# Two heads of a pair on separate row halves of the matrix array in a cross-attention layer

### What is the reference?

```python
x = x + xattn(layernorm(x), ctx, mask, ...)   # 128 queries, 2048 keys, 16 heads of 16
x = x + attn(layernorm(x), ...)
x = x + ffn(layernorm(x), ...)                # 8 experts, the best 2 of each token

def xattn(hidden_states, memory_tokens, memory_mask, norm_w, wq, wk, wv, wo, wg):
    x = rmsnorm(hidden_states, norm_w)
    q = (x @ wq.T).reshape(B, L, NH, HD)
    k = (memory_tokens @ wk.T).reshape(B, M, NH, HD)
    v = (memory_tokens @ wv.T).reshape(B, M, NH, HD)
    attn = jnp.einsum('blhd,bmhd->bhlm', q, k) * HD ** -0.5
    attn = jnp.where(memory_mask[:, None, None, :], attn, -jnp.inf)
    attn = jnp.nan_to_num(jax.nn.softmax(attn, axis=-1), nan=0.0)
    out = jnp.einsum('bhlm,bmhd->blhd', attn, v).reshape(B, L, C) @ wo.T
    return jax.nn.sigmoid(x @ wg.T) * out
```

### What does the change do?

Each head of a pair gets its own half of the array's rows: head 0 rows 0 to 63, head 1 rows 64 to 112, each with a mask row of its own. A piece is now 512 keys of both heads, in two matmuls that each use one half of the rows and write one bank each. The maximum of a pair is combined in one reduction instead of two. GpSimd writes all 113 constant rows of a stack before its loads, five in place of three, overwrite the others; so a stack's loads wait for GpSimd. The loads of `wo` and `wo2` (256 KB each) move to the start, that of `wqkv` (768 KB) ahead of stacks 2 and 3; all three stood between the lower and the upper stacks.

```diff
@@ -33,15 +33,16 @@
 PAIRS = NH // 2
-ROWS = 2 * HD * 3
-ONES_ROW, MASK_ROW = ROWS, ROWS + 1
-KROWS = ROWS + 2
+HALF_ROWS = 64
+ONES_ROW, MASK_ROWS = 0, (1, 112)
+HEAD_ROWS = 16
+KROWS = 113
+HEAD_K = (slice(0, HALF_ROWS), slice(HALF_ROWS, KROWS))
 BANK = 512
...
 KB = S // P
-HALF = 2 * BANK
-NPIECE = NH * S // HALF
+NPIECE = PAIRS * KCH
 CHUNKS = PAIRS * KB // 2
...
@@ -70,14 +71,13 @@
     c = np.zeros((P, C_ALL), np.float32)
-    r = np.arange(ROWS)
     scale = HD ** -0.5
-    for j in range(2):
-        own = (r % (2 * HD)) // HD == j
-        c[:ROWS, C_M0 + j] = own * scale
-        c[:ROWS, C_S0 + j] = (own & (r // (2 * HD) == 1)) * -scale
+    for j, (first, rest_part) in enumerate(((16, 16), (64, 80))):
+        c[first:first + 3 * HD, C_M0 + j] = scale
+        c[rest_part:rest_part + HD, C_S0 + j] = -scale
+        c[MASK_ROWS[j], C_M0 + j] = 1.0
+        c[MASK_ROWS[j], C_KS], c[MASK_ROWS[j], C_KB] = -MASKED, MASKED
     c[ONES_ROW, C_KS], c[ONES_ROW, C_KB] = 0.0, 1.0
-    c[MASK_ROW, C_KS], c[MASK_ROW, C_KB] = -MASKED, MASKED
     c[:, C_EPS] = LN_EPS / (1.0 - LAM_INIT) ** 2
...
@@ -246,26 +247,31 @@
             load(nw[:], norm_w, "nw")
-            load(mask_u8[ONES_ROW:MASK_ROW + 1, :], mask2, "mask")
+            sp.wait_ge(mask_pads, 1)
+            for row in MASK_ROWS:
+                load(mask_u8[row:row + 1, :], mask1, "mask")
             load(wv_s[:], wv, "wv")
+            load(wo_s[:], wo, "wo")
+            load(wo2_s[:], wo2, "wo2")
 
             def load_stack(p):
-                m, own = p // 4, slice(32 * (p % 4), 32 * (p % 4) + 32)
-                for part, tile in enumerate((k_hi, k_hi, k_lo)):
-                    sp.dma_start(stack(p)[32 * part:32 * part + 32].bitcast(F32),
-                                 tile[own, m, :].bitcast(F32)).then_inc(kst_loaded[p], 16)
+                m, first = p // 4, 32 * (p % 4)
+                sp.wait_ge(kst_const, p + 1)
+                for row, tile, own, n in ((48, k_hi, first, 2 * HD), (16, k_hi, first, HD), (32, k_lo, first, HD),
+                                          (80, k_hi, first + HD, HD), (96, k_lo, first + HD, HD)):
+                    sp.dma_start(stack(p)[row:row + n].bitcast(F32),
+                                 tile[own:own + n, m, :].bitcast(F32)).then_inc(kst_loaded[p], 16)
 
...
             load_stack(1)
+            sp.wait_ge(q_turned, 2)
+            load(wqkv_s[:], wqkv, "wqkv")
             for dst, src in ((bo_s, bo), (lam_s, lams), (wr_s, wr)):
...
             load_stack(3)
-            sp.wait_ge(q_turned, 2)
-            for dst, src, name in ((wo_s, wo, "wo"), (wqkv_s, wqkv, "wqkv"), (wo2_s, wo2, "wo2")):
-                load(dst[:], src, name)
             sp.wait_ge(k_hi_done, 2 * KCH)
...
@@ -278,7 +284,7 @@
             for p in range(PAIRS):
-                sp.wait_ge(kst_loaded[p], 48)
+                sp.wait_ge(kst_loaded[p], 80)
             load_gate_up(0)
...
@@ -328,8 +334,10 @@
                     act.wait_ge(qg_proj, 1)
-                    nc.scalar.activation(q_tok[:], ps[:, 5, 0:C].rearrange("t (p r) -> t p r", p=PAIRS).unsqueeze(2)
-                                         .broadcast_to([T, PAIRS, 3, 2 * HD]),
+                    act.wait_ge(q_pads, 3)
+                    nc.scalar.activation(q_tok[:, :, HEAD_ROWS:HEAD_ROWS + 6 * HD].rearrange("t p (j n d) -> t p j n d", j=2, n=3),
+                                         ps[:, 5, 0:C].rearrange("t (p j d) -> t p j d", p=PAIRS, j=2).unsqueeze(3)
+                                         .broadcast_to([T, PAIRS, 2, 3, HD]),
                                          ACT.Copy).then_inc(q_tok_kept, 1)
...
@@ -452,7 +460,13 @@
             nc.gpsimd.memset(power[:], -0.5).then_inc(warm_in, 1)
+            nc.gpsimd.memset(mask_u8[:].bitcast(F32), 0.0).then_inc(mask_pads, 1)
             nc.gpsimd.memset(row_max[:], 0.0).then_inc(max_pads, 1)
+            nc.gpsimd.memset(part_max[:], FLOOR).then_inc(max_pads, 1)
+            nc.gpsimd.memset(q_tok[:], 0.0).then_inc(q_pads, 1)
+            pool.wait_ge(q_pads, 1)
+            for row in MASK_ROWS:
+                nc.gpsimd.memset(q_tok[:, :, row:row + 1], 1.0).then_inc(q_pads, 1)
             pool.wait_ge(warm_in, 2)
...
@@ -461,7 +475,7 @@
             def const_rows(p):
-                r = slice(ONES_ROW, KROWS)
+                r = slice(0, KROWS)
                 nc.gpsimd.tensor_scalar(stack(p)[r], mask_u8[r, :], cs[r, C_KS:C_KS + 1], cs[r, C_KB:C_KB + 1],
...
@@ -473,20 +487,17 @@
             pool.wait_ge(wv_split, 1)
-            link(nc.gpsimd.memset(qstack[ONES_ROW:KROWS, :, :, :].bitcast(F32), 1.0))
-            nc.gpsimd.memset(qstack[ONES_ROW:ONES_ROW + 1, :, :, :].bitcast(F32), 0.0).then_inc(q_rows, 1)
-            pool.wait_ge(q_rows, 1)
-            pool.wait_ge(ld["mask"], 16)
+            pool.wait_ge(ld["mask"], 32)
             pool.wait_ge(ld["cst"], 16)
...
             const_rows(1)
+            const_rows(2)
+            const_rows(3)
             pool.wait_ge(ctx_lo_done, KC * KCH)
...
             pool.wait_ge(v_pads, 2)
-            const_rows(2)
-            const_rows(3)
 
...
@@ -496,10 +507,10 @@
             split(1, "wo", wo_s, wo_hi[:], wo_lo[:])
-            split(2, "wqkv", wqkv_s, wqkv_hi[:], wqkv_lo[:])
             pool.wait_ge(vproj, KB)
...
                 const_rows(p)
+            split(2, "wqkv", wqkv_s, wqkv_hi[:], wqkv_lo[:])
             split(3, "wo2", wo2_s, wo2_hi[:], wo2_lo[:])
...
@@ -640,32 +651,30 @@
             def max_piece(a):
-                h, half = divmod(a, 2)
-                p, j = divmod(h, 2)
+                p, c = divmod(a, 4)
                 if a % 4 == 0:
-                    pe.wait_ge(kst_loaded[p], 48)
+                    pe.wait_ge(kst_loaded[p], 80)
                     pe.wait_ge(kst_const, p + 1)
...
                 if a == 0:
-                    pe.wait_ge(q_rows, 1)
                     pe.wait_ge(q_kept, 2)
...
                     pe.wait_ge(piece_max, a - 1)
-                for n in range(2):
-                    keys = slice(half * HALF + n * BANK, half * HALF + (n + 1) * BANK)
-                    last = nc.tensor.matmul(ps[:, 2 * (a % 2) + n, :], qstack[0:KROWS, p, j, :], stack(p)[0:KROWS, keys],
+                keys = slice(c * BANK, (c + 1) * BANK)
+                for j, rows in enumerate(HEAD_K):
+                    last = nc.tensor.matmul(ps[:, 2 * (a % 2) + j, :], qstack[rows, p, j, :], stack(p)[rows, keys],
                                             start=True, stop=True)
...
             def turn_max(p):
-                pe.wait_ge(rowmax, 2 * p + 2)
+                pe.wait_ge(rowmax, p + 1)
                 if p >= 5:
...
                 for j in range(2):
-                    last = nc.tensor.transpose(ps[0:ONES_ROW + 1, max_bank(p), j * T:(j + 1) * T], row_max[:, j, :],
+                    last = nc.tensor.transpose(ps[:, max_bank(p), j * T:(j + 1) * T], row_max[:, j, :],
                                                ident)
...
@@ -718,8 +727,7 @@
             for p in range(PAIRS):
-                mine = q_tok[:, p].rearrange("t b r -> t (b r)")
-                last = nc.tensor.transpose(ps[0:ROWS, 6 + p // 4, (p % 4) * T:(p % 4 + 1) * T], mine, ident)
+                last = nc.tensor.transpose(ps[:, 6 + p // 4, (p % 4) * T:(p % 4 + 1) * T], q_tok[:, p, :], ident)
                 if p % 4 == 3:
...
@@ -967,15 +975,15 @@
                 pairs = slice(4 * half, 4 * half + 4)
-                qp = ps[0:ROWS, 6 + half, :].rearrange("r (p t) -> r p t", t=T)
+                qp = ps[:, 6 + half, :].rearrange("r (p t) -> r p t", t=T)
                 for j in range(2):
-                    nc.vector.tensor_scalar(qneg[0:ROWS, j, pairs], qp, cs[0:ROWS, C_S0 + j:C_S0 + j + 1], None,
+                    nc.vector.tensor_scalar(qneg[:, j, pairs], qp, cs[:, C_S0 + j:C_S0 + j + 1], None,
                                             ALU.mult).then_inc(vchain, 1)
...
                 for j in range(2):
-                    nc.vector.scalar_tensor_tensor(qstack[0:ROWS, pairs, j, :], qp, cs[0:ROWS, C_M0 + j:C_M0 + j + 1],
-                                                   qneg[0:ROWS, j, pairs].bitcast(F32), ALU.mult,
+                    nc.vector.scalar_tensor_tensor(qstack[:, pairs, j, :], qp, cs[:, C_M0 + j:C_M0 + j + 1],
+                                                   qneg[:, j, pairs].bitcast(F32), ALU.mult,
                                                    ALU.add).then_inc(q_kept, 1)
...
@@ -984,17 +992,16 @@
                 dve.wait_ge(piece, a + 1)
-                nc.vector.tensor_reduce(part_max[:, a:a + 1], ps[:, 2 * (a % 2):2 * (a % 2) + 2, :], AX.XY,
+                p, c = divmod(a, 4)
+                if a == 0:
+                    dve.wait_ge(max_pads, 2)
+                nc.vector.tensor_reduce(part_max[:, p, :, c], ps[:, 2 * (a % 2):2 * (a % 2) + 2, :], AX.X,
                                         ALU.max).then_inc(piece_max, 1)
-                if a % 2 == 1:
```

(22 more changed lines are left out.)

### What does the profiler show before the change?

How to read it: one execution, slowest core, us unless ns; L and a number is a source line. 1 busy time by engine, 2 the same in 40 slices (tenths; PEclk the granted TensorE clock), 3 DMA queues, 4 the chain that set the end, 5 groups by cost and what they waited for, 6 DMA issues and landing times.

```text
span 165.0 us, 3386 instructions
## 1 busy us (share of the span) xinstructions
PE 156.8 (95%) x1352; PEld 132.3 (80%) x1352; DVE 109.9 (67%) x188; ACT 88.8 (54%) x158; POOL 114.6 (69%) x77
## 2 busy tenths in 40 slices
PE   7999999999999999999999698988999999999993
PEld 7986899987888888888898643487798788888893
DVE  0698797869878888887135689799454845334452
ACT  3495454367776877776964182150151499333440
POOL 1037999602699938999999799949920089999800
PEclk9999999999999999999999999999999999999999
DMA  5990089799999379706048000000390884000000
GB/s 161 316 347 4 4 167 212 171 216 276 248 246 248 111 270 429 322 8 250 4 163 346 6 2 0 0 0 0 85 427 0 276 304 185 4 0 0 0 0 32
DMA packets 6451, 24.10 MB, mean 146 GB/s; under 512 B 1314, under 2 KB 1826, under 8 KB 4644
## 3 DMA queue, kind: packets, MB, share of 16 engines
q1 hardware_dynamic: 6148, 23.37, 45.9%
q10 hardware_dynamic: 288, 0.52, 0.9%
HBM read 17.47 MB, written 0.13 MB: 107 GB/s over the span
## 4 chain that ended last, share of the span: by engine, by line
PE 83%; DVE 9%; POOL 4%; ACT 1%; issue 1%; DVEq 0%; POOLq 0%
PE ps L581 14%; PE ps L634 12%; PE ps L686 11%; PE ps L700 10%; PE ps L659 9%; PE ps L882 7%; PE ps L640 6%; PE ps L798 4%; PE ps L818 3%; PE ps L866 2%; POOL gate_up_lo L509 1%; POOL prod L533 1%; DVE h L933 1%; PE ps L668 1%; PE ps L626 1%
## 5 line engine op out<-in xcount | busy, mean ns | idle before, releaser
L987 DVE TENSOR_REDUCE part_max<-ps 128x1 f32<-128x1024 f32 x32 | 38.0, 1220 | 9.4 <-PE ps L659 9.3
L359 ACT ACTIVATE probs<-ps 128x512 f32<-128x512 f32 x64 | 35.2, 598 | 10.8 <-PE ps L686 10.4
L509 POOL TENSOR_TENSOR gate_up_lo<-gate_up,gate_up_hi 128x1024 fp32r<-128x1024 f32 x16 | 37.8, 2385 | 0.3
L514 POOL TENSOR_TENSOR down_lo<-down,down_hi 128x1024 fp32r<-128x1024 f32 x8 | 19.0, 2392 | 9.5 <-ACT down_hi L375 9.5
L700 PE MATMUL ps<-probs,vals 128*32 128x128 f32 x512 | 17.3, 276 | 0.0
L1174 DVE SCALAR_TENSOR_TENSOR th<-th,ps 128x512 f32<-128x512 f32 x8 | 5.5, 689 | 14.9 <-ACT th L424 14.9
L700 PEld LDWEIGHTS ps<-probs,vals 128*32 128x32 f32 x512 | 13.0, 109 | 2.2
L640 PE MATMUL ps<-cs 128*128 128x128 f32 x112 | 14.2, 275 | 0.0
L640 PEld LDWEIGHTS ps<-cs 128*128 128x128 f32 x112 | 13.5, 192 | 0.5 <-issue 0.5
L424 ACT ACTIVATE th<-ps,half_rstd 128x512 f32<-128x512 f32 x8 | 5.5, 687 | 12.6 <-PE ps L634 12.5
L686 PE MATMUL ps<-qstack,kstack_a 98*128 98x256 f32 x64 | 11.7, 300 | 0.2 <-ACT vals L347 0.2
(11 more groups left out here) (189 smaller groups left out, 351.3 us busy)
## 6 DMA issues: line engine op xcount, KB each, us to landing
gate_up<-in_wgu SPq DMA_DIRECT2D x8, 1024.0 KB, 6.3
down<-in_wdn SPq DMA_DIRECT2D x8, 512.0 KB, 4.3
kstack_a<-k_hi SPq DMA_DIRECT2D x8, 256.0 KB, 4.4
kstack_b<-k_hi SPq DMA_DIRECT2D x8, 256.0 KB, 6.8
ctx_raw<-in_ctxT SPq DMA_DIRECT2D x3, 512.0 KB, 6.8
kstack_a<-k_lo SPq DMA_DIRECT2D x4, 256.0 KB, 4.7
kstack_b<-k_lo SPq DMA_DIRECT2D x4, 256.0 KB, 8.6
wqkv_s<-in_wqkv SPq DMA_DIRECT2D x1, 768.0 KB, 7.0
```

The lines of the kernel that those rows point to most:

```text
L359: nc.scalar.activation(probs[g % PT][:], ps[:, score_bank(g), :], ACT.Exp).then_inc(expd, 1)
L509: nc.gpsimd.tensor_tensor(gu_lo[e][:, kc, :], gu_w[e][:, kc, :], gu_hi[e][:, kc, :].bitcast(F32), ALU.subtract).then_inc(gu_lo_done, 1)
L514: nc.gpsimd.tensor_tensor(dn_lo[e][:], dn_w[e][:], dn_hi[e][:].bitcast(F32), ALU.subtract).then_inc(dn_lo_done, 1)
L987: nc.vector.tensor_reduce(part_max[:, a:a + 1], ps[:, 2 * (a % 2):2 * (a % 2) + 2, :], AX.XY, ALU.max).then_inc(piece_max, 1)
```

### How fast was the old version?

| what | before |
|---|---|
| time, median of 3 runs | 167.97 us (167.47 to 168.14) |
| the profiled execution | 166.96 us, span 165.0 us |
| busy share of the span: PE, DVE, ACT, POOL | 95%, 67%, 54%, 69% |
| the chain that ended last, by engine | PE 83%, DVE 9%, POOL 4% |
| granted TensorE clock | full speed in all slices |
| DMA rate in the slices from 37.1 to 53.6 us | 276, 248, 246, 248 GB/s |

### Did it help?

Run time went up by 4.7%.

| | before | after |
|---|---|---|
| time, median | 167.72 us | 175.5 us |
| ratio after / before | | 1.047 (95% interval 1.039 to 1.055) |
| profiled execution: span | 165.0 us | 173.7 us |

The kernel is 4.7% slower. One of the four runs of after, 180.44 us, was a slow one and is left out of the ratio; the other three took 175.06 to 175.71 us. The first fence is the DMA part of the page of after, 40 equal slices of 4.34 us: busy share of the 16 engines in tenths, and the rate.

A forecast was written before the change was run, and what follows sets the result against it. TensorE's gapless chain bounds the rounds (3.3 to 5.9 us saved, early pieces up to 1.4 more); GpSimd behind them allows 2.5 + 0.84 = 3.3 us. About 3 us off 168: predicted 165.0 us, range 163.2 to 167.3.

The forecast's parts named there:

- The step that failed: Upper stack loads: 1.3 MB less queued ahead, about 5 us at 248 GB/s, against 2.1 us waiting for constant rows.
- "in all": Stack loads and the first expert's load behind them: some 2.5 us earlier, after the wait for constant rows.
- The strongest contrary case that the prediction named: Twenty stack loads for twelve, behind GpSimd, finish 4 us later, pushing expert split and root 3.2 us, to 171.2; slower 0.11.
- A round saves 0.25 to 0.45 us: Cross-attention rounds on TensorE: each saves 0.25 to 0.45 us, 13 rounds 3.3 to 5.9 us.
- the 0.46 expected: A round's piece matmuls on TensorE: 0.91 us falls to about 0.46 if the row halves overlap.
- The term that was mis-sized: Round's last score, waiting for ScalarE's second exponential (ends 56.61 us): not much before 56.9; weighing then started at 57.17.
- The early pieces: Six pieces ahead of the attention rounds: up to 1.4 us more saved.
- GpSimd as the limit: Behind the rounds, GpSimd's expert splits before the norm's root limit the gain to 2.5 + 0.84 = 3.3 us.

### Why was the prediction wrong?

The forecast was 165.0 us, 3 us faster. The change took 175.5 us against 167.72 (ratio 1.047, 1.039 to 1.055).

**Main cause: the stack loads of 16 rows.** The change gives each head its own half of the rows, so four of the five loads of a stack cover 16 partitions instead of 32. While the upper stacks (those of the last four pairs) load, the rate is about 155 GB/s instead of about 250, with the DMA engines busy throughout in both. The first expert's weights are loaded behind the last stack and land at 71.3 us instead of 62.5. GpSimd splits expert weights in program order ahead of the root of the next layer's norm; it is done at 101.0 us instead of 91.9, and the root starts 8.3 us later, which is nearly the 8.7 us by which the span grew. A second route, through VectorE's part of that norm, comes out equally late in this run (the attention rounds end 3.5 us later, and three VectorE operations take 2.5 us each); it is fed by the same late loads. Two runs isolate the loads. With this cut of the loads alone, the old kernel took 174.81 us (1.041, 1.034 to 1.048), and its chain that ended last runs through the last stack load, the expert's load, the splits and the root. With the same bytes in three loads of 32 rows, some of which bring other keys than the product needs, the changed kernel took 167.56 us (0.999, 0.995 to 1.002). The number and the size of the loads are not it: five loads of the same sizes, cut by keys so that each covers 32 rows, took 167.87 us (0.999, 0.996 to 1.002).

The step that failed is the one that kept 248 GB/s for the new loads: the prediction counted the bytes that left the queue and the wait for constant rows, and expected the stacks 2.5 us earlier "in all". They came 8.9 us later, seen at the load behind them. The sum had a slip as well: 5 us less 2.1 is about 3, not 2.5; beside 8.9 us the wrong way it changes nothing. Nor is the rate the whole error of this step: with loads of 32 rows in the changed kernel the experts' weights came only 1.4 us earlier, since GpSimd writes the upper stacks' constant rows behind the value projections, and the first upper load went out at 39.0 us, against 38.2 before. The strongest contrary case that the prediction named, twenty loads that finish 4 us late and push the expert split and the root, has the path right and the lateness at less than half. Its cause, the number of loads and the wait for GpSimd, was not the one: as many loads over 32 rows cost nothing.

The Trainium skill, page "SBUF — State Buffer", section "Door 1: The DMA port swizzle", says that a transfer's rate depends on how many of SBUF's 16 DMA ports its partitions reach, and gives 104 GB/s for partitions 0 to 15, 189 for 0 to 31 and 328 for all 128, at 1 MiB. The order agrees here: about 155 GB/s where a third of the bytes is in loads of 32 rows and the rest in loads of 16, 246 to 276 where all are of 32 (with the 128-row loads still draining in the first of these slices), and 419 to 424 for the 128-row expert loads. The figures do not: queued loads of 32 rows and of 128 rows ran faster here than the page's 189 and 328, and the measurement decides. That ports are the mechanism is the page's statement; the runs show only the dependence on rows.

**"A round saves 0.25 to 0.45 us": it saves nothing.** A round of the attention is two pieces (the matmuls that find the largest scores), the scores again in four chunks, their exponentials and four weighings. The row halves overlap in part, so a round's two pieces take 0.66 us instead of 0.91, not the 0.46 expected. But the scores behind them wait for the exponentials, 0.78 us instead of 0.51, and two rounds take 6.46 us as against 6.47. With one matmul of each piece left out of the old kernel, which removes 0.45 us a round, two rounds still took 6.47 us. The chain of waits had run through TensorE without a gap, but a gapless engine is not a bound: two scores, two exponentials, the last score and the weighing are the round, and the pieces fill the time in which ScalarE works. The term that was mis-sized is the time from the end of the second exponential to the weighing. The prediction let the last score end 0.3 us after it (56.61 to 56.9). Before, the weighing started 0.56 us after it (57.17), and with the row halves 0.55 us after it (52.62 + 1.09 = 53.71 to 54.26): nothing was left to win.

**The early pieces: forecast at up to 1.4 us saved, in fact they cost more.** A piece by itself between value projections takes 0.42 us from its start to the next instruction (28.11 to 28.53), against 0.47 before, but the six matmuls of the projection behind it take 0.90 us instead of 0.70. With loads of 32 rows, where no piece waits for a load, this makes some 0.9 us for the six pieces, and the rounds' scores begin 1.0 us later than before (37.16 against 36.13). In the changed kernel itself the lower stacks, too, came late by their 16-row loads, so that pieces waited some 2.8 us for them, the scores began 2 to 3 us later, and the rounds ended 3.5 us later.

**GpSimd as the limit: right in place, wrong in sign.** GpSimd's order did set the end, as the prediction said, and the constant rows did cost 2.1 us each. With wide loads the experts landed 1.4 us earlier (61.1 against 62.5) and the root began at 92.9 us, as before: GpSimd had become free earlier, at 91.3 us, but the sum that the root reads came no earlier. The rounds ended 1.5 us later than before (VectorE's last denominators at 88.40 us against 86.85), and with GpSimd idle the norm's first operation took 0.43 us instead of 1.87, which made up for it. So even without the slow loads the change would have saved nothing: neither TensorE nor GpSimd gave what the forecast took from them.

### What carries over to other kernels?

When a layout changes which partitions a load covers, price the load anew by its rows: the upper stacks' bytes moved at 217 to 248 GB/s in loads of 32 rows and at about 155 to 175 when two thirds of them were in loads of 16, whatever the number of loads. An engine without gaps on the chain may only be filling another's latency, so before counting its saved work, look for what the instruction behind that work waits for next; leaving half of the work out shows it. And see what stands behind a transfer in its queue and in program order: here the loads of one stage decided when the next stage could start.

### What did the runs show of the hardware?

Two matmuls on separate row halves, alone between other work, are hardly faster than two on the full rows (0.42 us against 0.47), and the projection behind them takes 0.2 us longer. The first fence is the chain of before, the second that of the changed kernel with its stack loads widened to 32 rows (start us, us, engine, line, count; L659 and L667 are the pieces, L581 and L591 the projection):

```profile
28.14 0.47 PE ps L659 x2
28.61 0.70 PE ps L581 x6
```

```profile
28.40 0.43 PE ps L667 x2
28.83 0.90 PE ps L591 x6
```

In TensorE's timeline, half of the 0.2 us lies right behind the piece and half between the projection's last matmul and the next piece; no run shows why. Two such pairs in a row take 0.66 us against 0.91, so the overlap is partial.
VectorE's small operations on SBUF tiles are stretched while GpSimd subtracts weights. The first fence is VectorE's timeline of after; the second is the same two operations in the chain of the changed kernel with its stack loads widened to 32 rows, the third the first of them in the chain of before (start us, us, engine, tile, line):

```profile
93.82 2.49 DVE L941 SCALAR_TENSOR_TENSOR h<-xsum,x 128x256 f32<-128x256 f32 x1
96.35 2.47 DVE L945 CUSTOM_DVE_ANT_0 junk<-h 128x256 f32<-128x256 f32 x1
```

```profile
91.90 0.43 DVE h L940
...
92.36 0.42 DVE junk L944
```

```profile
90.35 1.87 DVE h L933
```

In the first, GpSimd subtracts from 93.69 to 101.02 us without a pause; in the second it idles from 91.3 to 92.9 us; in the third its subtraction ends at 91.93 us, and the operation 0.29 us after that. So late weight splits delay the norm twice: they hold the root, and they stretch the sums that it needs. The Trainium skill, page "SBUF — State Buffer", section "Who interferes with whom", says that a VectorE operation with two SBUF inputs and a GpSimd operation that reads SBUF contend for a shared port pair, which is an exclusive lock. The traces agree: in the first fence each of the two operations lasts about as long as one subtraction (7.33 us for three).

TensorE's granted clock, at its full level (2.4 GHz) in all slices before, averaged 0.70 of it from 99.9 to 104.2 us of after, which is a mix of that level and the lower one (1.2 GHz). TensorE had been idle for 2.2 us up to 96.4 us and for 3.5 us up to 101.7 us, waiting for this norm. A pair of matmuls of the next projection then took 0.63 us in place of 0.40.
